# Splitting the second attention's weighted values into two halves and setting them between the score pairs

## What was changed

It cuts weighted_values into weighted_rest (the matmuls with the rest keys, which now start the sum in the bank) and weighted_main (those with the main keys, which end it). In the second attention TensorE's order puts the halves between single score pairs; on ScalarE the copies of the first two groups come one or two exponentials later. The first attention keeps its places and calls both halves one after the other, the rest half now first.

```diff
 ScalarE
-                    for k in range(2, 5):
+                    for k in range(2, 6):
                         exponential(b, 1, k)
                     copy_outputs(b, 1, 0)
-                    exponential(b, 1, 5)
                     exponential(b, 1, 6)
                 if first:
                     transposed_input(a)
                 if second:
+                    exponential(b, 1, 7)
                     copy_outputs(b, 1, 1)
-                    for k in range(7, PAIRS):
+                    for k in range(8, PAIRS):
                         exponential(b, 1, k)
                     copy_outputs(b, 1, 2)
                     copy_outputs(b, 1, 3)
 TensorE
-            def weighted_values(b, l, g):
-
-                wait(pe, exped[l], b, GROUP_PAIRS[g])
+            def weighted_rest(b, l, g):
+
+
+                wait(pe, exped[l], b, 1 if g < 2 else 6)
                 if g >= 2:
                     wait(pe, o_out[l], b, g - 1)
                 if g == 0:
                     wait(pe, v_ready[l], b, 5)
-                for c in range(2):
-                    for j in range(PER_GROUP):
-                        quad = slice(QUAD * j, QUAD * (j + 1))
-                        n = SCORE_ORDER.index((g, j if c == 0 else None))
-                        values = (v_rest if c else v_main)[l]
-                        mm = nc.tensor.matmul(bank(4 + g % 2)[quad, :], values[:, 4 * g + j, :],
-                                              probs[:, n % RING, :], start=(c == 0), stop=(c == 1),
-                                              tile_position=(0, QUAD * j))
+                for j in range(PER_GROUP):
+                    n = SCORE_ORDER.index((g, None))
+                    nc.tensor.matmul(bank(4 + g % 2)[QUAD * j:QUAD * (j + 1), :], v_rest[l][:, 4 * g + j, :],
+                                     probs[:, n % RING, :], start=True, stop=False, tile_position=(0, QUAD * j))
+
+            def weighted_main(b, l, g):
+
+                wait(pe, exped[l], b, GROUP_PAIRS[g])
+                for j in range(PER_GROUP):
+                    n = SCORE_ORDER.index((g, j))
+                    mm = nc.tensor.matmul(bank(4 + g % 2)[QUAD * j:QUAD * (j + 1), :], v_main[l][:, 4 * g + j, :],
+                                          probs[:, n % RING, :], start=False, stop=True, tile_position=(0, QUAD * j))
                 mm.then_inc(pv[l].sem, 1)
+
+            def weighted_values(b, l, g):
+
+                weighted_rest(b, l, g)
+                weighted_main(b, l, g)
...
                 if second:
-                    for k in range(2, 5):
-                        score_pair(b, 1, k)
-                    weighted_values(b, 1, 0)
+
+                    score_pair(b, 1, 2)
+                    weighted_rest(b, 1, 0)
+                    score_pair(b, 1, 3)
+                    weighted_rest(b, 1, 1)
+                    score_pair(b, 1, 4)
+                    weighted_main(b, 1, 0)
                     score_pair(b, 1, 5)
                     score_pair(b, 1, 6)
+                    weighted_main(b, 1, 1)
                 if first:
                     wait(pe, k1t_out, a, 1)
                     wait(pe, xq_out, a, 2 * TILES)
                     transposed(bank(6), x_whole).then_inc(xs_tr.sem, 1)
                 if second:
-                    weighted_values(b, 1, 1)
+                    score_pair(b, 1, 7)
+                    weighted_rest(b, 1, 2)
+                    score_pair(b, 1, 8)
...
                     keys_and_values(a)
                 if second:
-                    for k in range(7, PAIRS):
-                        score_pair(b, 1, k)
-                    weighted_values(b, 1, 2)
-                    weighted_values(b, 1, 3)
+                    weighted_rest(b, 1, 3)
+                    score_pair(b, 1, 9)
+                    weighted_main(b, 1, 2)
+                    weighted_main(b, 1, 3)
```

## What the kernel has to compute

```python
scores = jnp.einsum('bhqd,bhkd->bhqk', q, k) / jnp.sqrt(jnp.asarray(HEAD_DIM, q.dtype))
probs = jax.nn.softmax(scores, axis=-1)
ctx = jnp.einsum('bhqk,bhkd->bhqd', probs, v)
```

## Baseline

| what | number |
|---|---|
| time, median of 3 runs (lowest to highest) | 535.98 us (534.18 to 538.49) |
| time of the profiled execution; its span | 537.64 us; 535.6 us |
| TensorE busy | 482.5 us, 90% of the span |
| VectorE busy | 326.3 us, 61% |
| ScalarE busy | 271.9 us, 51% |
| chain that ended last, by engine | TensorE 65%, VectorE 20%, ScalarE 11% |
| chain, weighted values (L1900) | 11% of the span, the largest line |
| chain, exponentials (L856) | 4% |
| mean granted TensorE clock | 0.954 of full speed |

### One profiled run, no edit

One profiled execution on the slowest core, in us unless ns is written; L12 is line 12 of the kernel. 1 busy time (PEld: TensorE's weight loads), 2 busy tenths in 40 slices (PEclk: granted clock), 3 DMA queues, 4 the chain that ended last, 5 costly groups with the idle time before them and its releaser, 6 DMA issues.

```text
span 535.6 us, 10157 instructions
## 1 busy us (share of the span) xinstructions
PE 482.5 (90%) x3659; PEld 276.8 (52%) x3659; DVE 326.3 (61%) x1081; ACT 271.9 (51%) x472; POOL 98.8 (18%) x114
## 2 busy tenths in 40 slices
PE   5999698998999999799899998999589889998997
PEld 1424334342244443244437884359468248876786
DVE  7888559859469789869786335175865123700132
ACT  2374245745553862853674446636334665454342
POOL 5400200030200003063003200450050410014000
PEclk9999899998899999999997999999959799999899
DMA  6790100000100000003000103010111410011000
GB/s 192 235 295 23 37 1 0 1 21 0 38 1 0 2 2 20 2 21 93 1 2 16 45 23 109 10 31 10 44 39 31 114 36 21 23 40 35 1 21 20
DMA packets 31975, 22.16 MB, mean 41 GB/s; under 512 B 5672, under 2 KB 28472, under 8 KB 31928
## 3 DMA queue, kind: packets, MB, share of 16 engines
q1 hardware_dynamic: 29528, 17.90, 11.8%
q0 software_dynamic: 1536, 3.15, 2.1%
q10 hardware_dynamic: 864, 0.47, 0.3%
HBM read 13.98 MB, written 7.54 MB: 40 GB/s over the span
## 4 chain that ended last, share of the span: by engine, by line
PE 65%; DVE 20%; ACT 11%; issue 3%; DMA 1%; POOL 0%; ACTq 0%; DVEq 0%; POOLq 0%
PE ps L1900 11%; PE ps L1837 8%; DVE q_feat L1467 7%; PE ps L1744 6%; ACT probs L856 4%; PE ps L1676 3%; PE ps L1884 3%; PE ps L1926 3%; PE ps L1910 2%; PE ps L1881 2%; PE ps L1824 2%; PE ps L1825 2%; PE ps L1932 2%; ACT L802 2%; PE ps L1827 2%
## 5 line engine op out<-in xcount | busy, mean ns | idle before, releaser
L1467 DVE TENSOR_REDUCE q_feat<-ps 128x6 f16<-128x924 f32 (+1 forms) x96 | 93.5, 1016 | 45.1 <-PE ps L1926 31.0
L856 ACT ACTIVATE probs<-ps 128x1024 f32<-128x1024 f32 x80 | 77.8, 1026 | 18.8 <-PE ps L1884 11.9
L1676 PE MATMUL ps<-ones,ident 128*128 128x512 f16 x188 | 52.8, 397 | 5.8 <-DVE minus_round L1091 4.5
L1837 PE MATMUL ps<-ew,hidden 128*128 x360 | 52.1, 290 | 0.3 <-ACT hidden L780 0.3
L1837 PEld LDWEIGHTS ps<-ew,hidden 128*128 128x128 f32 x360 | 45.3, 198 | 2.7 <-issue 2.0
L1824 PE MATMUL ps<-tile_hot,eb_rows 128*128 128x128 f16 x180 | 41.0, 228 | 4.0 <-ACT slot_t L771 4.0
L1825 PE MATMUL ps<-slot_t,ew_hi 128*128 128x128 f16 x180 | 41.2, 229 | 0.1
L1826 PE MATMUL ps<-slot_t,ew_hi 128*128 128x128 f16 x180 | 40.9, 227 | 0.0
L1827 PE MATMUL ps<-slot_t,ew_lo 128*128 128x128 f16 x180 | 40.8, 227 | 0.0
L771 ACT ACTIVATE slot_t<-ps 128x256 f16<-128x256 f16 x45 | 17.3, 383 | 46.2 <-PE ps L1811 46.1
L1926 PE MATMUL ps<-k_blocks,q_hi_t 64*128 64x462 f16 (+1 forms) x192 | 34.4, 356 | 5.0 <-DVE q_feat L1467 2.7
(11 more groups left out here) (311 smaller groups left out, 880.1 us busy)
## 6 DMA issues: line engine op xcount, KB each, us to landing
slot_rows<-slots_in SPq DMA_DIRECT2D x9, 256.0 KB, 3.4
slots_out<-hidden SPq DMA_DIRECT2D x9, 256.0 KB, 2.3
hidden<-moe_w_dram SPq DMA_DIRECT2D x1, 2048.0 KB, 9.5
slots_in<-slot_rows SPq DMA_DIRECT2D x2, 960.0 KB, 7.9
x_in<-x_dram SPq DMA_DIRECT2D x4, 256.0 KB, 2.7
out_dram<-y_sum SPq DMA_DIRECT2D x4, 256.0 KB, 2.2
slot_rows<-slots_in SPq DMA_DIRECT2D x3, 192.0 KB, 4.0
slots_out<-hidden SPq DMA_DIRECT2D x3, 192.0 KB, 2.1
```

Of the source, the lines that this page charges most:

```text
L856: nc.scalar.activation(probs[:, slot:slot + 2, :], bank(2 * (k % 2), 2).rearrange("p (c t) -> p c t", c=2), ACT.Exp).then_inc(exped[l].sem, 1)
L1467: nc.vector.tensor_reduce(shift[:, :, h0:h0 + n], scores.rearrange("p s (h k) -> p s h k", k=KEYS), AX_X, ALU.max, negate=True).then_inc(m ...
L1676: nc.tensor.matmul(bank(i), ident16[:], ones16[:].unsqueeze(1).broadcast_to([P, TILES, P]), start=True, stop=True)
L1837: mm = nc.tensor.matmul(slot_out_bank(m, k)[:, at:at + D], slot_hidden[:, k % 2, c], ew2_flat[:, c * D:][:, bass.ds(first_of[m, k], D)], s ...
```

## Measured

Faster: a run takes 1.4% less time than it did.

| | before | after |
|---|---|---|
| time, median of 4 runs each (lowest to highest) | 536.0 us (534.18 to 538.49) | 528.85 us (526.96 to 529.9) |
| ratio, 95% interval | | 0.986 (0.9811 to 0.9908) |
| time of the profiled execution; its span | 537.64 us; 535.6 us | 526.96 us; 525.0 us |
| TensorE busy | 482.5 us | 480.0 us |
| mean granted TensorE clock | 0.954 | 0.966 |

The kernel became 7.15 us faster by the medians. By their spans the profiled executions lie 10.6 us apart, because that of before was a long one of its kind and that of after the shortest of its own.

A forecast was written before the change was run, and what follows sets the result against it. It took ScalarE and TensorE taking turns in the second attention as the bound; gains of 2.5, 3 and 1 us in the first, third and last elements sum to 6.5 us less, 529.5 us, range 525 to 535.

The forecast's parts named there:

- The total: Whole kernel: 2.5 us in the first element, 3 in the third, 1 in the last, 6.5 us less in sum: 529.5 us.
- Filling the waits gives 3.5 us in the third element: Third element's second attention: rest halves in TensorE's waits let output transposes begin at 342.0 instead of 345.45; summed as 3 us.
- The walk: Third element: from 330.78, ScalarE's work with about 1 us of waits, then a last half of 0.9 us, ends at 342.0.
- the clock as a risk to the gain: First and last elements: if the clock stays low at the halves, TensorE's work fills the stretch; gain nearly nothing.
- 2.5 us in the first element: First element's second attention: busier waits spare the fallen clock in part, 2.5 us less.
- Nothing in the second element: Second element: no gain, because VectorE's chain brings keys and values at 230.4 and the outputs queue behind that.
- 1 us in the last element, where the clock stays low: Last element's second attention: the clock has fallen, busier waits spare it only in part, 1 us less.
- way to a slower kernel: First, third and last elements: clock falls, double-length halves delay score pairs, later copies hold banks, 537 us; slower 0.05.
- Exponentials that run past the copies: Second attention on ScalarE: later output copies let the exponentials run on, part of the 3.5 us in the third element.

## Looking back

### Why the prediction was right, and which of its steps were not

**The main cause.** TensorE kept its full clock in the second attention of the first and third batch elements; the new order itself gave the smaller part. A stretch here runs from the first score pair of an element's second attention to the transposes of its outputs. Before, its waits between the first score pairs were followed by stretches at half the clock, in which the first group's sixteen weighted values and the next score pairs took up to twice as long; the change filled those waits. In the first element the granted clock over the stretch went from 0.82 to 1.00 and the stretch from 19.03 to 14.77 us, in the third from 0.90 to 1.00 and from 17.41 to 14.31. With the old order kept and useless matmuls put into the same waits, the clock also stood at 1.00, and these stretches were 16.22 and 15.76 us: the clock alone gives 2.81 of 4.26 us and 1.65 of 3.10, and the order the other 1.45 in each. The second part is steady; the first varies with the execution: in another profile with TensorE's old order, where only ScalarE's copies came later, the same two stretches were 18.05 and 18.53 us, at 0.91 and 0.82. In the changed kernel and in two variants that keep TensorE's new order they were 14.77 and 14.31 each time, at 1.00. The kernel with useless matmuls took 527.3 us (ratio 0.9898, 0.9833 to 0.9963, against the kernel before), the changed one 528.85 (ratio 0.986, 0.9811 to 0.9908); the two were measured beside separate runs of the kernel before, with medians of 532.84 and 536.0 us.

**The total: right, in part by luck.** I forecast 529.5 us; it was 528.85, from 536.0. I had added up 6.5 us from the four elements, and the two profiles' stretches shrank by 8.48; the medians of four executions each lie 7.15 us apart, and the kernel before by itself varied from 530.08 to 537.55 us in twelve others, with its clock. And half or more of the gain in the first and third elements came by another way than the one I had walked through.

**Filling the waits gives 3.5 us in the third element: the size was right (3.10; I had put 3 into the sum), the reason only in half.** I walked the new order through at the full clock and compared it with the old order as it stood in the trace, at a clock of 0.90. The walk itself held: I put about 1 us of waits ahead of ScalarE's exponentials, and there were 0.51 and 0.68. The other side was misread: I wrote that the clock had fallen in the first and last elements, but in the third too the first eight weighted values took 1.67 us where later ones took 1.07. ScalarE's idle 1.97 us ahead of its first copy, which I put down to the order, was 0.53 in this element with the old order and useless matmuls in the waits, at the full clock. So the difference held both things. At equal clock the order is worth 1.45 us; the other 1.65 is the clock. I named the clock as a risk to the gain, and it was the larger part of the gain.

**2.5 us in the first element: too small.** It gained 4.26 us. I had supposed that the clock would be spared only in part, and it did not fall at all: 1.00 in the changed kernel and in two variants with TensorE's new order (14.77 us each time).

**Nothing in the second element: right.** 16.99 us before, 17.01 after. VectorE brings the keys and values last, and TensorE waits 2.17 us for them in the changed kernel, 0.70 before. The clock was at 1.00 here from the start.

**1 us in the last element, where the clock stays low: right (1.14).** It fell at about 414 us, eight weighted values of the rest keys took 1.92 us, and ScalarE waited 0.71 and 1.15 us for scores queued behind them. With six useless matmuls, three ahead of and three behind the first two score pairs there, the clock held at 1.00 and the stretch fell from 15.38 to 13.79 us. A second cost I had only in my way to a slower kernel: TensorE waited 0.94 us for ScalarE's later copy of the second group.

**Exponentials that run past the copies: no part of it.** I had counted on ScalarE's later copies as a part of the mechanism. With ScalarE's old order put back, the first three stretches were 14.77, 16.98 and 14.31 us, as with the change (14.77, 17.01, 14.31), and the last was 14.20 against 15.38, without the wait of 0.94 us. With the later copies alone the sum of the four stretches was 69.67 us against 69.95, and the one time taken was 536.35 us.

**The way to a slower kernel, the clock fallen in all three and the later copies holding the banks:** in the trace both happened only in the last element, and even there the stretch was shorter than before.

### What to carry to other kernels

When a new order fills TensorE's short waits, read the granted clock of the stretch on both sides before crediting the order: of 4.26 us saved in the first element, 2.81 were the clock. A cheap separate test is to leave the order alone and put useless matmuls into the waits; here they held the clock at 1.00 and shortened the four stretches by 6.78 us, the change by 8.48. And a hand walk that compares one order at the full clock with another as traced at a lower one measures two things at once.

### What the runs showed of the hardware

The clock fell without any long pause. In the trace of the kernel before, TensorE's waits ahead of score pairs 2, 3 and 4 (counted from 0) were 0.34, 0.53 and 0.81 us in the first element, and the 6.5 us behind them ran at a mean granted clock of 0.53, near the lower of the two levels (1.2 and 2.4 GHz):

```profile
128.50:131.80 3.30, 1.67 (x9) 0.58 (x8) 2.95 (x14) 3.15 (x5) 0.00 (x0) 0.90 0.00 0
131.80:138.30 6.50, 6.46 (x30) 1.61 (x32) 5.92 (x33) 3.69 (x5) 0.00 (x0) 0.53 0.02 4
```

The second element has the same score pairs and the same three waits, and the clock stayed at 1.00 there. With TensorE's order as before and only ScalarE's copies moved later, the third element's score pairs took 0.61 us from the wait of 0.53 on; in the kernel before they still took 0.39 there, and the clock fell only in the weighted values behind them. So the waits alone do not decide it, and what does stays open. The Trainium skill, page "TensorE: Matmul & The Clock Gate", section "A second HAM failure mode: psum-queue depth-cycling", tells of a kernel in which short idles between groups of matmuls made the clock go to and fro. The trace agrees that short idles can be enough, with 0.81 us as the longest here; with useless matmuls in these waits the clock stayed at 1.00.

A busy engine is no sign of a fast one: in those 6.5 us TensorE is busy for 6.46 us. The same instructions, from score pair 4 through the transposes of the input, took 3.62 us (131.06 to 134.68) at the full clock, in the kernel of before with useless matmuls put into those waits.
